# Delta rule: blocks turned by VectorE, the inverse completed in the tile of its diagonal blocks, narrow weights in its levels, sums of squares by columns of ones

### What is the reference?

```python
q = _l2norm(qkv_c[..., :QD].reshape(Bq, Tq, NK, DK))
k = _l2norm(qkv_c[..., QD:2 * QD].reshape(Bq, Tq, NK, DK))
def step(S, inp):
    q_t, k_t, v_t, b_t, d_t = inp
    Sk = jnp.einsum('bhi,bhipj->bhpj', k_t, S)
    dv = b_t[..., None] * (v_t - Sk)
    upd = jnp.einsum('bhi,bhpj->bhipj', k_t, dv)
    S = S * d_t[:, :, None, :, None] + upd
    o = jnp.einsum('bhi,bhipj->bhpj', q_t, S)
    return (S, o)
```

### What does the change do?

- The 8 turns of XTa by TensorE, and ScalarE's stores of them to X, are gone. VectorE turns 32x32 blocks of XTa by its own transpose, into Xe (blocks 0 and 2, one iteration ahead) and X (blocks 0 and 1).
- The level t1 is 16 products of 32x32 by 32 columns for the two blocks it needs; it was 8 products of 128x128 by 64.
- x21 has weights of 128x32 (were 64x64); xtb, 8 products of 128x128 by 128 columns with ScalarE's stores of 128x512, becomes xt, with weights of 128x64 by 64 columns, stored in two parts (VectorE and ScalarE). All further blocks go into XTa itself; XTb is gone, and the solve reads XTa.
- t1, x21 and xt handle all 8 units with one semaphore; they had two groups of four.
- The sums of squares are 4 products with weights of ones (128x32) over 256 columns of squares, each into 32 partitions; they were 8 products with the squares as weights and one column. VectorE turns the 128x256 result before it reads it.
- The blocks of the next iteration are fetched behind t1 of this one; that was behind x12 for two iterations ahead.

```diff
--- before.py
+++ after.py
...
         tmp = sb("tmp", [P, BLK // QUARTERS * BLK])
         halfw = sb("halfw", [P, 1])
         XTa = [sb(f"XTa{i}", [P, U, P]) for i in range(2)]
-        X = sb("X", [P, U, P])
-        T1x = sb("T1x", [P, U, P])
+        Xe = sb("Xe", [P, U, HALF])
+        X = sb("X", [HALF, U, HALF])
+        T1 = sb("T1", [P, U, HALF])
         T2 = sb("T2", [P, U, HALF])
-        XTb = sb("XTb", [P, U, P])
         ktok = sb("ktok", [P, CH, D])
         vn = sb("vn", [P, U, D])
         S = sb("S", [P, HH, D])
         rms = sb("rms", [P, U])
         gated = sb("gated", [P, HH, T])
         PJ = [banks[0], banks[1]]
-        XG = [banks[4], banks[3]]
-        LV = [banks[5], banks[2]]
+        T1B, X21B, XTB, TWO = banks[5], banks[2], banks[4], [banks[5], banks[3]]
         AB = [banks[3], banks[2]]
         KU, QO = banks[4], banks[5]
         DSB, YB = banks[6], banks[7]
...
                 for k in range(QUARTERS):
                     sp.dma_start(ins["xt_blocks"][b % 2].rearrange("u n (m four) c -> four (u n) m c", four=QUARTERS)[k],
                                  W[k * BLK:(k + 1) * BLK]).then_inc(w_written, 16)
-                sp.wait_ge(w_written, (j + 1) * 16 * QUARTERS)
 
             def inverses_in(b):
 
             blocks_out(0, 1)
             sp.wait_ge(inits, INITS)
             inverses_out(0, 0)
+            sp.wait_ge(w_written, 16 * QUARTERS)
             inverses_in(0)
             blocks_in(0, 1)
             blocks_out(0, 2)
             inverses_out(0, 1)
-            inverses_in(1)
             blocks_in(0, 2)
             decay_rows(0, AHEAD)
 
             def body(hk, b, final):
                 it = number(hk, b)
                 keys = keys_of(hk, b, final)
+                if values_of(hk, b, final) is not None:
+                    sp.wait_ge(t1_ready, it + 1)
+                    sp.wait_ge(w_written, (it + 2) * 16 * QUARTERS)
...
 
             def sum_squares(h, b):
 
+                pe.wait_ge(inits, INITS)
                 pe.wait_ge(squared, number(h, b) * 2 + 2)
-                for n in range(CH):
-                    for e in range(2):
-                        last = nc.tensor.matmul(YB[:, 2 * n + e:2 * n + e + 1], sq[:, e, n * P:(n + 1) * P], ones1[:],
-                                                start=True, stop=True)
+                for r in range(NB):
+                    here = slice(r * BLK, (r + 1) * BLK)
+                    last = nc.tensor.matmul(YB[here, 0:2 * CH * BLK].rearrange("p (m t) -> p m t", t=BLK), ones[:],
+                                            sq[:].rearrange("p e (n t) -> p (e n) t", t=P)[:, :, here], start=True, stop=True)
                 last.then_inc(summed, 1)
 
             def turn_outputs(f, e):
...
                 j = None if keys is None else number(*keys)
                 XA, L, A = XTa[b % 2], Nt[b], attT[b]
 
-                def level_x21(g):
+                def level_t1():
+                    pe.wait_ge(xe_ready, it + 1)
+                    for u in range(U):
+                        for n in range(2):
+                            here = slice((2 * n + 1) * BLK, (2 * n + 2) * BLK)
+                            last = nc.tensor.matmul(T1B[here, u * BLK:(u + 1) * BLK], L[:, u, here], Xe[:, u, n * BLK:(n + 1) * BLK], start=True, stop=True)
+                    last.then_inc(t1_ready, 1)
+
+                def level_x21():
                     pe.wait_ge(inits, INITS)
-                    pe.wait_ge(t1_dve, it * 2 + g + 1)
-                    pe.wait_ge(t1_act, it * 2 + g + 1)
+                    pe.wait_ge(t1_dve, it + 1)
+                    for u in range(U):
+                        last = nc.tensor.matmul(X21B[BLK:HALF, u * BLK:(u + 1) * BLK], XA[:, u, BLK:HALF], T1[:, u, BLK:HALF], start=True, stop=True)
+                    last.then_inc(x21_ready, 1)
+
+                def level_xt():
+                    pe.wait_ge(inits, INITS)
+                    pe.wait_ge(t1_act, it + 1)
+                    for u in range(U):
+                        last = nc.tensor.matmul(XTB[HALF:P, u * HALF:(u + 1) * HALF], T1[:, u, :], odd(XA[:, u, :]), start=True, stop=True)
+                    last.then_inc(xt_ready, 1)
+
+                def level_t2(g):
+                    if g == 0:
+                        pe.wait_ge(inits, INITS)
+                        pe.wait_ge(x21_stored, it + 1)
                     for u in range(GU):
-                        last = nc.tensor.matmul(LV[g][0:HALF, u * BLK:(u + 1) * BLK], XA[0:HALF, GU * g + u, 0:HALF], T1x[0:HALF, GU * g + u, 0:BLK],
-                                                start=True, stop=True)
-                    last.then_inc(x21_ready, 1)
-
-                def level_xtb(g):
-                    for u in range(GU):
-                        last = nc.tensor.matmul(XG[g][:, u * P:(u + 1) * P], T1x[:, GU * g + u, :], XA[:, GU * g + u, :], start=True, stop=True)
-                    last.then_inc(xtb_ready, 1)
-
-                def level_t2(g):
-                    pe.wait_ge(inits, INITS)
-                    pe.wait_ge(x21_stored[g], it * 2 + 2)
-                    for u in range(GU):
-                        last = nc.tensor.matmul(LV[g][HALF:P, u * HALF:(u + 1) * HALF], L[0:HALF, GU * g + u, HALF:P], X[0:HALF, GU * g + u, 0:HALF],
+                        last = nc.tensor.matmul(TWO[g][HALF:P, u * HALF:(u + 1) * HALF], L[0:HALF, GU * g + u, HALF:P], X[:, GU * g + u, :],
                                                 start=True, stop=True)
                     last.then_inc(t2_ready, 1)
 
                 def level_x12(g):
                     pe.wait_ge(inits, INITS)
-                    pe.wait_ge(t2_stored[g], it * 2 + 2)
-                    pe.wait_ge(xtb_stored[g], it * 2 + 2)
+                    pe.wait_ge(t2_stored[g], it + 1)
+                    if g == 0:
+                        pe.wait_ge(xt_act, it + 1)
                     for u in range(GU):
-                        last = nc.tensor.matmul(XG[g][0:HALF, u * HALF:(u + 1) * HALF], T2[HALF:P, GU * g + u, :], XTb[HALF:P, GU * g + u, HALF:P],
+                        last = nc.tensor.matmul(TWO[g][0:HALF, u * HALF:(u + 1) * HALF], T2[HALF:P, GU * g + u, :], XA[HALF:P, GU * g + u, HALF:P],
                                                 start=True, stop=True)
                     last.then_inc(x12_ready, 1)
 
...
                             pe.wait_ge(z_ready, it * 2 + m + 1)
                     project_vz(*values, m)
 
-                def turn_blocks(g):
-                    for u in range(GU):
-                        last = nc.tensor.transpose(XG[g][:, u * P:(u + 1) * P], XA[:, GU * g + u, :], ident[:])
-                    last.then_inc(xt_turned, 1)
-
                 def project_keys(n):
                     pe.wait_ge(z_ready, it * 2 + n + 1)
                     project_kq(*keys, n)
 
-                def level_t1(g):
-                    pe.wait_ge(x_stored, it * 2 + g + 1)
-                    for u in range(GU):
-                        last = nc.tensor.matmul(LV[g][:, u * HALF:(u + 1) * HALF], L[:, GU * g + u, :], even(X[:, GU * g + u, :]),
-                                                start=True, stop=True)
-                    last.then_inc(t1_ready, 1)
-
                 done = min(it + AHEAD, ITERS) * 2 if final else (it + AHEAD) * 2
-                pe.wait_ge(xta_loaded[b % 2], (hk * 2 + b // 2 + 1) * 16 * NB)
-                turn_blocks(0)
                 if keys is not None:
                     project_keys(0)
-                pe.wait_ge(att_stored, done - 1)
-                turn_blocks(1)
-                if keys is not None:
                     project_keys(1)
+                pe.wait_ge(o_stored, it * CH + 1)
+                level_t1()
                 pe.wait_ge(y_added, it * 2 + 2)
                 for n in range(CH):
                     last = nc.tensor.transpose(YB[:, n * P:(n + 1) * P], kq[b][:, 0, n * P:(n + 1) * P], ident[:])
                 last.then_inc(k_turned, 1)
-                pe.wait_ge(o_stored, it * CH + 1)
-                level_t1(0)
-                pe.wait_ge(att_stored, done)
-                level_t1(1)
                 pe.wait_ge(v_conv, it * 6 + 6)
                 turn_values(0, DSB)
-                level_x21(0)
-                level_xtb(0)
-                level_x21(1)
-                level_t2(0)
-                level_xtb(1)
+                pe.wait_ge(att_stored, done)
+                level_x21()
+                level_xt()
                 pe.wait_ge(k_stored, it + 1)
                 turn_values(1, YB)
-                level_x12(0)
+                level_t2(0)
                 level_t2(1)
                 pe.wait_ge(v_stored, it * 2 + 1)
                 pe.wait_ge(o_scaled, it + 1)
                 turn_outputs(it, 0)
+                level_x12(0)
                 level_x12(1)
                 pe.wait_ge(x12_stored[0], it + 1)
+                pe.wait_ge(xt_dve, it + 1)
                 solve(0)
```

(108 more changed lines are left out.)

### Where does the old version spend its time?

The page is one execution under the profiler, slowest core; times in us unless marked ns, Lnnn a source line. Parts: engine busy times, 40 slices in busy tenths (PEclk is TensorE's granted clock), DMA queues, the critical chain, the costliest instruction groups (busy, mean ns, idle before and its releaser), DMA issues. The chain is left out here.

```text
span 3466.3 us, 62081 instructions
## 1 busy us (share of the span) xinstructions
PE 3098.5 (89%) x17732; PEld 2144.0 (62%) x17732; DVE 2034.3 (59%) x5250; ACT 1513.9 (44%) x4327; POOL 1765.7 (51%) x4471
## 2 busy tenths in 40 slices
PE   4599999999999999999999999999956973999988
PEld 3367777777676777777667777767733541444445
DVE  4366667666666666766666676666555133566621
ACT  2244555555554455455455555545421110555621
POOL 1566666666676666667666666667402034212000
PEclk7699999999999999999999999999976986999999
DMA  1111111111211111121121112112011001111000
GB/s 62 34 44 53 46 48 51 45 51 41 58 44 45 47 46 49 41 57 44 44 49 44 53 39 54 50 41 52 15 39 53 0 26 57 45 45 45 2 1 24
DMA packets 256279, 145.70 MB, mean 42 GB/s; under 512 B 219020, under 2 KB 229260, under 8 KB 254988
## 3 DMA queue, kind: packets, MB, share of 16 engines
q1 hardware_dynamic: 254700, 140.16, 14.7%
q10 hardware_dynamic: 1152, 0.69, 0.1%
HBM read 116.52 MB, written 23.86 MB: 40 GB/s over the span
## 5 line engine op out<-in xcount | busy, mean ns | idle before, releaser
L906 POOL TENSOR_TENSOR gd_tmp<-gd_W,gd_dg 128x60 f32<-128x60 f32 (+24 forms) x1984 | 547.7, 276 | 236.4 <-DMA gd_dg<-lt_blocks 82.9
L909 POOL TENSOR_TENSOR gd_W<-gd_W,gd_tmp 128x60 f32<-128x60 f32 (+24 forms) x1984 | 562.1, 283 | 157.0 <-POOL gd_tmp L906 0.2
L476 PE MATMUL bank<-xnT,gd_wvz 128*128 128x512 f32 x1024 | 484.6, 596 | 1.7 <-DVE gd_cvv L945 1.7
L945 DVE SCALAR_TENSOR_TENSOR gd_kq<-bank,gd_cw,gd_kq 128x511 f32<-128x511 f32 (+2 forms) x384 | 286.0, 745 | 77.5 <-ACT gd_kq L728 68.8
L889 POOL TENSOR_TENSOR gd_rms<-gd_ms,gd_halves 128x8 f32<-128x8 f32 x65 | 106.3, 1636 | 436.7 <-DVE gd_ms L1016 436.7
L945 DVE SCALAR_TENSOR_TENSOR gd_cvv<-bank,gd_cw,gd_cvv 128x511 f32<-128x511 f32 (+2 forms) x384 | 284.7, 742 | 68.2 <-ACT gd_cvv L733 65.8
L1812 DVE TENSOR_REDUCE at_mx<-bank 128x1 f32<-128x512 f32 (+3 forms) x352 | 208.2, 636 | 123.1 <-PE bank L1597 112.5
L464 PE MATMUL bank<-xnT,gd_wkq 128*128 128x512 f32 x512 | 262.9, 640 | 9.1 <-DMA gd_wkq<-in_w_kq 9.1
L476 PEld LDWEIGHTS bank<-xnT,gd_wvz 128*128 128x128 f32 x1024 | 186.1, 192 | 134.7 <-issue 124.6
L512 PE MATMUL bank<-gd_wo,gd_gated 128*128 128x256 f32 x1040 | 260.2, 384 | 1.7 <-DVE x L1028 0.9
L804 ACT ACTIVATE gd_qss<-bank,gd_gt 128x128 f32<-128x128 f32 x384 | 119.9, 363 | 296.0 <-PE bank L583 296.0
(11 more groups left out here) (196 smaller groups left out, 6762.2 us busy)
## 6 DMA issues: line engine op xcount, KB each, us to landing
gd_gm<-decay_rows SPq DMA_DIRECT2D x64, 512.0 KB, 3.7
gd_dg<-lt_blocks SPq DMA_DIRECT2D x256, 128.0 KB, 2.6
at_qp<-q_parts SPq DMA_DIRECT2D x8, 1152.0 KB
gd_wvz<-in_w_vz SPq DMA_DIRECT2D x16, 512.0 KB, 4.6
lt_blocks<-gd_Nt SPq DMA_DIRECT2D x256, 32.0 KB, 1.7
xt_blocks<-gd_W SPq DMA_DIRECT2D x256, 32.0 KB, 2.0
gd_XTa<-xt_blocks SPq DMA_DIRECT2D x256, 32.0 KB, 1.9
spl_basis<-in_spl_basis SPq DMA_DIRECT2D x16, 320.0 KB, 3.0
```

The source lines that it names most:

```text
L476: last = nc.tensor.matmul(PJ[m % 2][:], wvz[:, c, m * D:(m + 1) * D], xnT[:, c, b * T:(b + 1) * T], start=(c == 0), stop=(c == CK - 1))
L906: nc.gpsimd.tensor_tensor(part, W[:, 0:rows, s:s + 1].broadcast_to((P, rows, cols)), dg[:, s:s + 1, s + 1:].broadcast_to((P, rows, cols)), ...
L909: last = nc.gpsimd.tensor_tensor(W[:, 0:rows, s + 1:], W[:, 0:rows, s + 1:], part, ALU.add)
L945: return nc.vector.scalar_tensor_tensor(dst[:, s:], bank[:, 0:T - s], cw[b][:, n, k:k + 1], dst[:, s:], ALU.mult, ALU.add)
```

### How long did it take before?

| | |
|---|---|
| median of 3 runs | 3467.68 us (3460.67 to 3474.18) |
| the profiled execution: its time, its span | 3468.27 us, 3466.3 us |
| busy in the span: TensorE, VectorE, GpSimd, ScalarE | 3098.5, 2034.3, 1765.7, 1513.9 us |
| busy in the stretch 1549 to 1587 (38.00 us): TensorE, VectorE, GpSimd, ScalarE | 37.12, 25.16, 25.71, 19.66 us |
| start of two iterations that follow each other (first block turn) | 1550.13, 1586.67 us |
| TensorE idle ahead of the first block turn after the hardware loop turned, at 1511.84 us | 2.24 us |
| 16 passes of x12 (first group) and t2 (second group), which stand together from 1561.20 to 1562.10 us | 0.90 us |
| granted clock of TensorE, 1000 to 2000 us | 0.99 |

### What did the forecast say?

TensorE's queue was taken to bound the delta rule: 8.0 us out, 5.4 in, 2.6 saved x 64 = 166 us without the new wait, 135 with it, likeliest 155; predicted 3312 us, range 3230 to 3390.

### What happened to the run time?

The kernel now needs 6.7% less time.

The changed kernel takes 3232.11 us (median of 4, 3224.78 to 3240.3) against 3467.27 us before (median of 4); the ratio is 0.9326, 95% interval 0.9304 to 0.9347. The profiled span went from 3466.3 to 3233.7 us, at a mean granted clock of 0.944 (0.946 before). One execution of one experiment was disturbed (5791.58 us, the three others 3242.4 to 3247.48 us) and is left out of its time and ratio.

A forecast was written before the change was run, and what follows sets the result against it.

The forecast's parts named there:

- TensorE sets the pace: In the delta rule's 64 iterations TensorE is busy 37.12 of 38.00 us, so what leaves its queue comes off the time.
- What leaves the queue, 8.0 us: TensorE, per iteration: block turns, first level, first x21 to second turn of values, sums of squares; 8.5 us, 8.0 without tails.
- What comes in, 5.4 us: TensorE, per iteration: new first level 1.2 us, x21, xt and first t2 3.0, sums of squares 1.2.
- The second half of the levels, "near zero": TensorE, later levels: loses its 0.5 us idle but also its overlap, so near zero net.
- The turns' 0.88 us counted in full: TensorE's queue, per iteration: two groups of block turns at 0.60 us, counted among what comes off.
- A new wait of 0.5 us at T1's copy: First level ends before VectorE finishes three taps of 2.31 us ahead of the T1 copy: some 0.5 us new waiting.
- VectorE gains 2.3 us per iteration: VectorE: five more turns and wider copies, about 2.3 us per iteration at 25.16 busy of 38.00, mostly under slack.
- ScalarE lost five copies per iteration and not six: ScalarE: the prediction said it loses six copies.
- Two to three tenths won back where the hardware loop turns: At the hardware loop's turn: two to three tenths are won back.

### Why was the prediction right in its direction and too high by 80 us?

The forecast was 3312 us, in a range from 3230 to 3390; the kernel took 3232.11 us, at the lower edge. That is 2 us inside the range. The main cause of the measured gain is that TensorE's queue, which sets the time in most of the iteration, became 4.73 us shorter per iteration of 36.54 us, by narrow products: t1 in 0.63 us instead of 1.73, the sums of squares in 0.57 instead of 1.71, the levels from x21 to the first solve in 5.10 instead of 6.71 (0.53 us of idle time in it), and the block turns, 0.88, gone. 3.65 us of it show.

- **TensorE sets the pace: right, but not everywhere.** With the old sums of squares alone the kernel took 3294.23 us; of the 1.14 us that they add to the queue, 1.02 show in the second and third period of the loop's body. With the old t1 alone it took 3264.38 us, and 0.7 to 0.9 of 1.10 us show. At the start of an iteration it is otherwise, see below.
- **What leaves the queue, 8.0 us: right within 0.2.** By their starts the block turns, t1, the stretch from the first x21 to the second turn of values and the sums of squares took 0.88, 1.73, 3.52 and 1.71 us, 7.84 in all.
- **What comes in, 5.4 us: the step that failed.** It was put as 1.2 us for t1, 3.0 for x21, xt and the first t2, and 1.2 for the sums of squares. They took 0.63, about 2.2 and 0.57 us, 3.4 in all. Two errors made it up. Narrow passes were priced by the 0.07 us of 64x64 weights, but weights of 32 columns cost less. (The weights of t1, told as 32x32, are 128x32.) In x21, with 128x32 weights, passes start 0.032 us apart, and with 64 columns of weights 0.058 us apart. And products that write different strips of 32 partitions overlap: with t1's same 32 passes in an order in which neighbours share a strip, the group took 1.03 us instead of 0.63. For the sums of squares both ends were named, 1.7 us one strip after another and 0.6 if the four overlap; the middle was taken, and the low end was measured.
- **How far four strips overlap.** The sums of squares, 8 passes of 256 columns in four strips, took 0.57 us; with 128x128 weights such a pass took 0.215 us (0.43 for the two of a product with the state), 1.72 for 8, so 3.0 times. That the strips overlap, and not only that narrow weights are cheap, is seen in the starts: four passes start 7 ns apart, and the next four 0.22 us later, the time of one. The trace agrees with the Trainium skill, "TensorE: Matmul & The Clock Gate", Part 3: Packing small matmuls, which tells that products whose outputs lie in different strips of 32 partitions run at the same time, and gives 2.38 times for three such strips.
- **The second half of the levels, "near zero": a little low.** The second t2 and x12 took 1.71 us, and 2.01 before with their 0.53 us of idle time, so 0.3 us was saved.
- **The turns' 0.88 us counted in full: wrong.** With 8 unread turns put back in TensorE's queue the kernel took 3237.87 us, the same within the error. Once the rest had shrunk, their 56 us were not on the path.
- **A new wait of 0.5 us at T1's copy: right in kind, wrong in place and size.** TensorE waits 0.43 us idle, 0.6 us in all, for VectorE's gate of z ahead of the second projection, and with other small losses 1.08 us per iteration come back. With that gate put first the wait turned up at T1's copy, with 0.73 us, and the kernel took 3221.43 us: it is VectorE's whole work from the last output to T1's copy, about 5.6 us, that bounds this stretch.
- **VectorE gains 2.3 us per iteration: right** (25.03 busy in the period before, 27.32 after), and mostly in its slack. ScalarE lost five copies per iteration and not six (4327 instructions before, 4007 after, over 64 iterations); no run shows that it mattered.
- **Two to three tenths won back where the hardware loop turns: not seen.** The stretch over the loop's turn is 3.8 us longer than the other periods before and 3.9 us longer after.

The forecast gain of 155 us is 2.42 us per iteration: 2.6 from the queue and 0.18 lost. The iteration read in the trace (36.54 us before, 32.89 after) saved 4.73 in the queue, 2.13 more than forecast, 2.0 of it by the narrow passes, and lost 1.08, 0.9 more. The two errors partly cancel; their difference, 1.23 us x 64 = 79 us, accounts for the 80 us by which the forecast was off. That it fits to 1 us is chance, as the mean saving over all periods is 3.54 us and not 3.65, and part of the gain lies outside them.

What the rest of the change brings is shown by the kernel with t1, squares and turns on TensorE in the old form: 3352.84 us, a period 1.58 us shorter than before. The 1.61 us saved from the first x21 to the first solve account for that; that it comes from the narrow x21 and xt alone, and nothing from fewer stores by ScalarE or the later fetch, was not run apart. Some 10 us of the gain lie ahead of the first iteration: the first turn of keys starts at 135.08 us and started at 145.47, though it now stands behind t1. With single edits to the changed kernel it started between 138.7 and 144.9 us, so how much of this is steady is open.

### What carries over to other kernels?

Count a small float32 product by the columns of its weights and by the strip of 32 partitions that it writes: with the few columns that these products stream, weights cut from 128 columns to 64 cost about half as much per pass (passes 0.058 us apart instead of 0.112), weights cut to 32 less than a third (0.032), and an order that alternates strips hides passes behind each other. Take work out of the busiest engine's queue where that engine is truly the last to arrive; where another engine runs without a gap, as VectorE did at the start of each iteration, the work had cost next to nothing there (3237.87 us with the turns put back, 3232.11 without), and changing the order mostly moves the wait.

### What did the runs show of the hardware?

- Time in the queue per float32 pass, the group's distance divided by its passes: 0.108 us with 128x128 weights over 64 columns (t1 before), 0.067 us with 64x64 or 128x64 weights over 64 columns (t2, xt), 0.032 to 0.037 us with 128x32 weights over 32 columns in one strip, 0.020 us when two strips alternate. Halving the rows of the weights at 64 columns changed nothing (xt against t2).
- Median distance from the start of one pass to the next within a group, without what is lost at the group's borders: 112 ns with 128 columns of weights, whether 1 column streams (the old sums of squares), 64 (t1 before) or 128 (xtb); 216 ns with 256 columns (products with the state); 58 ns with 64 columns of weights, over 32 columns (x21 before) or 64 (t2, xt); 32 ns with 128x32 weights over 32 columns (x21). In different strips: 7 ns.
- Where a group of full width borders on a narrow one, some 0.1 us is lost: the output products ahead of the sums of squares took 0.44 us before (1566.14 to 1566.58) and 0.54 us after (1458.43 to 1458.97). With only the sums of squares back in their full-width form they took 0.44 us again (1464.50 to 1464.94). "TensorEngine Tiling (Array Packing)" of the Trainium skill, Key Properties, states that changing the tiling mode drains the engine. These rows fit that; that a drain is what takes the 0.1 us, no row shows.
- VectorE's turn of 32x256 in blocks took 0.43 us, as long as its copy of 32x256 (0.42 us), and the one of 128x256 out of PSUM 0.45 us, where a copy of that size out of PSUM (L1067) took 0.42 us: a turn by blocks costs little more than a copy.
